# Constant products on TensorE between the steps of the last attention turn

## What was changed

Fourteen new units W0 to W13 stand in the last turn's plan, at steps 5.75, 6.75, ... 18.75: each behind all else that TensorE does in its step. Each does six products of constant tables, 128 x 128 by 128 x 512 in f16, into its bank. No engine empties it: TensorE itself signals the bank as free. The results are not used.

```diff
+WARM = {f"W{n}": (s + 0.75, None, None) for n, s in enumerate(range(5, 19))}
...
-LAST_AT = planned(LATE_PLAN, VALUES, LISTED, OUT, SUMS, ROUTE)
+LAST_AT = planned(dict(LATE_PLAN, **WARM), VALUES, LISTED, OUT, SUMS, ROUTE, list(WARM))
...
     def plan(self):
-        return PLAN if self.has_next else LATE_PLAN
+        return PLAN if self.has_next else dict(LATE_PLAN, **WARM)
...
+                elif u in WARM:
+                    for n in range(6):
+                        last = mm(bank[:, 0:4 * P], ident16, square16[:, 0:4 * P], start=True, stop=True)
+                    last.then_inc(unit_filled, 1)
+                    pe.sem_inc(unit_freed[t.bank(u)], 1)
+                    return
```

## The computation

```python
x = x + _L0_xattn_ref(ctx_1024, _layernorm(x), ...)   # layer norms, q, k (rotated), v, softmax, @ Wo
x = x + _L0_ffn_ref(_layernorm(x), ...)               # top 2 of 8 experts
# attention: keys and values from the context (256) and from the latents (256)
sim = jnp.einsum('bhid,bhjd->bhij', q, k); attn = jax.nn.softmax(sim, axis=-1)
out = jnp.einsum('bhij,bhjd->bhid', attn, v); out = out.reshape(b, m, INNER) @ Wo
# experts
scores = xf @ Wr + br
_, top_idx = jax.lax.top_k(scores, K)
h = jax.nn.gelu(jnp.einsum('td,edp->etp', xf, W1) + b1[:, None, :])
y = jnp.einsum('etp,epd->etd', h, W2) + b2[:, None, :]
out = jnp.einsum('te,etd->td', router_weights, y)
```

## Baseline

| what | value |
|---|---|
| median of 3 runs | 718.23 us (716.74 to 720.86) |
| profiled execution: time / span in the trace | 718.44 us / 716.3 us |
| TensorE matmul, busy share of the span | 86% |
| VectorE / ScalarE, busy share | 68% / 58% |
| mean granted TensorE clock | 0.947 of full |

### Profiler output for the unedited kernel

How to read it: one execution, slowest core, us unless ns; L and a number is a source line. 1 busy time by engine, 2 the same in 40 slices (tenths; PEclk the granted TensorE clock), 3 DMA queues, 4 the chain that set the end, 5 groups by cost and what they waited for, 6 DMA issues and landing times.

```text
span 716.3 us, 18314 instructions
## 1 busy us (share of the span) xinstructions
PE 618.0 (86%) x6327; PEld 487.1 (68%) x6328; DVE 483.6 (68%) x1171; ACT 414.8 (58%) x1028; POOL 160.7 (22%) x204
## 2 busy tenths in 40 slices
PE   1989999999999999999999655369999999999950
PEld 0657667676675775776766343269999999999950
DVE  4558568868778688688686756647566666666626
ACT  3377576575765766765757651045555555555527
POOL 2221311212202312112120000024333333333310
PEclk9999999999999999999999877569999999999995
DMA  8501011020020020100217210011111111111118
GB/s 280 174 31 59 1 41 36 1 74 3 1 75 1 2 75 2 43 33 1 74 35 280 77 38 29 15 39 44 44 51 51 44 44 52 50 45 44 51 63 318
DMA packets 28421, 43.38 MB, mean 61 GB/s; under 512 B 3833, under 2 KB 21057, under 8 KB 28353
## 3 DMA queue, kind: packets, MB, share of 16 engines
q1 hardware_dynamic: 23168, 31.69, 13.2%
q0 software_dynamic: 3840, 10.49, 4.6%
q10 hardware_dynamic: 1360, 0.53, 0.3%
HBM read 33.40 MB, written 9.44 MB: 60 GB/s over the span
## 4 chain that ended last, share of the span: by engine, by line
issue 51%; PE 31%; POOLq 12%; DMA 3%; DVE 2%; ACT 2%; DVEq 0%; SPq 0%; POOL 0%; ACTq 0%
PE psS L1293 11%; PE psO L1305 7%; PE proj L1305 7%; POOLq L551 5%; PE psT L1293 4%; POOLq L527 2%; PE proj L1281 1%; ACT weights L766 1%; POOLq L544 1%; POOLq L557 1%; DMA weights<-yrows 1%; POOLq L535 1%; POOLq L530 1%; DMA yrows<-early,yids 1%; DMA tables<-in_tables 1%
## 5 line engine op out<-in xcount | busy, mean ns | idle before, releaser
L1128 PE MATMUL proj<-weights 128*128 128x256 f16 (+1 forms) x960 | 139.8, 298 | 4.9 <-POOL weights L546 4.9
L699 ACT ACTIVATE early<-psS,negmax 128x512 f32<-128x512 f32 x128 | 88.2, 689 | 69.0 <-DVE negmax L972 68.2
L1128 PEld LDWEIGHTS proj<-weights 128*128 128x128 f16 x960 | 91.4, 99 | 44.4 <-issue 13.5
L694 ACT ACTIVATE early<-psT 128x512 f32<-128x512 f32 x128 | 76.2, 595 | 39.7 <-PE psT L1235 38.1
L741 ACT ACTIVATE early<-psS,b1cur 128x128 f32<-128x128 f32 x236 | 67.4, 370 | 39.3 <-PE psS L1293 39.3
L1235 PE MATMUL psT<-tables,early 128*128 128x128 f32 x512 | 82.4, 284 | 6.4 <-ACT early L694 5.8
L1293 PE MATMUL psS<-early 128*128 128x128 f16 x1416 | 87.5, 222 | 0.0
L972 DVE TENSOR_REDUCE negmax<-psS 128x1 f32<-128x512 f32 x128 | 81.9, 681 | 7.1 <-PE psS L1224 7.0
L1293 PEld LDWEIGHTS psS<-early 128*128 128x128 f16 x1416 | 83.0, 99 | 2.3 <-issue 0.3
L1235 PEld LDWEIGHTS psT<-tables,early 128*128 128x128 f32 x512 | 57.5, 143 | 34.8 <-issue 28.8
L1095 DVE TENSOR_SCALAR early<-early 128x512 f16<-128x512 f32 x78 | 34.3, 440 | 62.1 <-ACT early L741 56.8
(11 more groups left out here) (161 smaller groups left out, 942.2 us busy)
## 6 DMA issues: line engine op xcount, KB each, us to landing
stage<-in_W SPq DMA_DIRECT2D x24, 512.0 KB, 4.1
weights<-in_W SPq DMA_DIRECT2D x4, 1024.0 KB, 6.9
weights<-yrows SPq DMA_DIRECT2D x8, 512.0 KB, 7.5
xrows<-xhl SPq DMA_DIRECT2D x8, 256.0 KB, 2.3
out<-x_all SPq DMA_DIRECT2D x8, 256.0 KB, 3.9
x_all<-in_x SPq DMA_DIRECT2D x1, 1792.0 KB, 10.7
weights<-in_ctx SPq DMA_DIRECT2D x1, 1792.0 KB, 15.2
weights<-in_Wkv SPq DMA_DIRECT2D x2, 512.0 KB, 6.4
```

Of the source, the lines that this page charges most:

```text
L694: nc.scalar.activation(pT[:, j % 2, r], psT[i % TB][:], ACT.Copy).then_inc(pt_ready, 1)
L699: nc.scalar.activation(p[:, s % PB], psS[s % SB][:], ACT.Exp, bias=negmax[:, s:s + 1], accum_out=rowsum[:, t.parity, q, hh:hh + 1]).then_i ...
L1128: last = mm(out, left[:, a, c], right[:, b, c], start=(n == 0 and c == 0), stop=(n == 2 and c == KC - 1))
```

## Forecast, written ahead of the run

The prediction took TensorE, VectorE and ScalarE waiting for each other in a loop as the bound. About 10 us added, less up to 1.9 and about 1.5 us back, net about 7: 725.0 us, range 717.5 to 731.0.

## Measured

New time over old: 1.0101, so slower.

The changed kernel took 726.01 us (median, 724.53 to 726.91) against 718.59 us of the kernel before (716.74 to 720.86) in the same comparison. The ratio is 1.0101 with a 95% interval of 1.0075 to 1.0126: slower by about 7 us.

The account below looks back on a forecast made before the run.

Parts of the forecast that it names:

- A unit costs about 1.4 us at full clock and 2.8 at half: Each added unit's time on TensorE, taken from twelve like products in 2.76 us at full clock: about 1.4 us, half clock 2.8.
- Units in steps 7, 8, 14 and 15: In the last turn, TensorE waits anyway at these steps, so the units there were claimed to be hidden.
- Steps 5 and 6: Last turn, first two steps with units: claimed to add about 1.5 us.
- Steps 9 to 11: Last turn: three units, less slack and what a clock kept at full gives back, claimed to add 2.5 us.
- Steps 12 and 13: Last turn, behind a TensorE wait and so partly at half clock: claimed to add 3 us.
- Steps 16 and 17: Last turn: step 16's unit at half clock claimed to add 2.8 us, step 17 about 0.5 us.
- The last unit keeps the clock for the tail's output projection: Step 18's unit keeps TensorE busy until nearer the tail's output projection: claimed to give up to 1.9 us back.
- 1.5 us more elsewhere: Other work that keeps its clock, place not named: claimed to give about 1.5 us back.
- The strongest way to the other side: Clock full through waits, half-clock work twice as fast, some 7 us, most units hidden: near 714 us; faster by over 0.5%: 0.14.

## Review

### Why the prediction was right on the total and wrong on part of the way

The main cause of the measured 7 us (726.01 against 718.59 us): the added products run on TensorE in its fixed order, and five of the fourteen units (steps 5, 10, 11, 12 and 16) stand ahead of results that ScalarE or VectorE is already waiting for. With these five alone the kernel took 726.76 us against 717.98 for the kernel before, at least as slow as with all fourteen (726.01); with the other nine alone it took 719.99; with all fourteen cut to one product of 8 columns each, 717.60. The two worst are those of steps 12 and 16: moved a quarter of a step, from behind the values' product to ahead of it and so into TensorE's own wait, with every product kept, they left 719.45 us.

Point by point. "Lag" is how far a kernel had fallen behind the kernel before at some point of its trace, counted from ScalarE's copy of the transposes at step 4, ahead of the first unit; "copy" is that copy at a later step.

- *A unit costs about 1.4 us at full clock and 2.8 at half.* Measured 1.47, and 2.74 and 2.70. The Trainium skill, "TensorE: Matmul & The Clock Gate", section "Back-to-back issue gap", gives N/2.4 + 2.5 ns for the spacing of single products at full clock, 216 ns for 512 columns. The trace agrees: six such products take 1.47 us, and one alone lasts 0.38, so they are (1.47 - 0.38)/5 = 218 ns apart. The same section puts a sustained stream with weight loads at about 131 ns per product; the trace does not agree with that, and the measurement decides.
- *Units in steps 7, 8, 14 and 15, where TensorE waits anyway, are hidden.* Borne out: between the copies of step 6 and step 9 the lag grew by 0.1 us (from 1.41 to 1.51), and between the copy of step 13 and the values' product of step 16, which waits for VectorE's division, by nothing (5.36 and 5.37).
- *Steps 5 and 6: 1.5 us.* Measured 1.41.
- *Steps 9 to 11: 2.5 us.* Measured about 1.5 (2.98 at the routing scores less 1.51 at the copy of step 9). The units kept the clock at full here (1.00 against 0.57 in 398 to 402 us), which gave back more than the unit of step 9 takes: the lag fell from 1.51 to 1.27 us between the copies of steps 9 and 10, and ScalarE's wait there, which the prediction named at 1.05 us, became 0.81. And what passed the lag on was not ScalarE waiting for transposes, as the prediction had it, but VectorE's addition to the routing scores: it waited 1.56 us for TensorE, where it had not waited before, and from there to its division, for which TensorE waits, VectorE waited for no other engine. With the five units alone the clock was at half here (0.50 in 398 to 402 us) and the lag at the scores 3.98 us.
- *Steps 12 and 13: 3 us.* Measured 2.4 (5.36 less 2.98), all of it the unit of step 12 at half clock, 2.74 us; with the nine units, of which step 13's is one, ScalarE's wait for the transposes was the 0.76 us of the kernel before.
- *Steps 16 and 17: 3.3 us* (with it the terms add up to 10.3, which the prediction rounds to 10). Measured 2.0 (7.39 less 5.36): the unit's 2.70 us, less the transposes behind it at full clock and no longer at half.
- *The last unit keeps the clock for the tail's output projection, 1.9 us back, and 1.5 us more elsewhere.* This is the step that failed, in sign. The projection became slower, 6.70 us and not 5.69, and so did the tail's routing product, 1.85 and not 1.44; from step 17 to the tail's routing scores the lag grew from 7.39 to 9.26 us. The last unit ended at about 438.9 us and the clock stayed at full through two small products of the tail, but then TensorE waited 2.05 us for VectorE, and the clock fell in the slice at 444 us, within 1.3 us ahead of the projection's start at 445.23. It came back only in the slice at 451, about 6 us into the projection. Before, it had fallen at 432 us, in a long wait, was low in the small products too, and came back in the slice at 442 us, some 4 us into the projection. Holding the clock longer is not needed for this, though: with only the units of steps 5, 10, 11, 12 and 16 the clock fell some 4 us ahead of it, the small products ran at half clock, and it still took 6.65 us, with the clock back after about 6. So the last unit gave nothing back, and the tail lost 1.6 to 1.9 us in each of the four profiled executions with full products, whichever units they had, and nothing with products of 8 columns. The Trainium skill, the same page, section "What's actually happening", has half clock as the default and activity as what releases it; the traces agree (a granted clock of 0.50 after the wait, and 1.00 again from 452 us on, behind the projection's products). They show besides that a unit that ended at 438.9 us did not hold the clock until 445.23.
- *The strongest way to the other side: the clock stays at full through the waits, and the kernel ends near 714 us.* It did not: the clock fell in the slices at 410, 427 and 444 us, in waits of 3.63, 4.96 and 2.05 us, and the two values' products behind the longer two took 1.98 us each, as before. With the units of steps 12 and 16 moved into those two waits, the same products took 1.09 us.

So the added work in the turn cost less than forecast (7.4 us at step 17, against a sum of 10), nothing came back in the tail, where up to 1.9 us had been forecast to, 1.9 us were lost there instead, the 1.5 us for other work (for which the prediction names no row) do not show behind step 17, and the two errors met near the measured total. That the direction was right follows from the mechanism; that 725.0 lies within about 1 us of 726.01 is partly luck. Of the 9.3 us of lag, 8.9 reached the end of the span, and the profiled execution was 1.0 us ahead of that of the kernel before when the first unit began, for a reason that the runs do not show. The hope behind such units is not empty: two of them inside the waits made the lag shrink by 0.9 us each time. But as far as these runs go it is never more than the rest of them costs, with 719.45 us the best with full products, against 717.98.

Open is why the clock came back 1.5 to 2 us later in the output projection in all four kernels with full products (three with the clock falling shortly ahead of it, one with it falling 4 us ahead) than in the kernel before. Whether one more unit directly ahead of the projection would have held the clock was not tried.

### What to carry to other kernels

Products that only keep TensorE busy are not free because TensorE "has idle time": ask at each place what stands behind them in TensorE's own order and which engine is waiting for that. The place for them is ahead of the instruction that does the waiting; behind it, the two worst ran at half clock on the path (2.74 and 2.70 us), and a quarter of a step in the plan, for these two, was worth about 6 us. And a clock that is kept at full at one place can be at half in the next expensive one all the same (here 6.70 us for the output projection, with 5.69 before), so read the clock at the work that you want to speed up.

### What the runs showed of the hardware that was not expected

- Kernels with nearly the same work can meet the clock's return at quite different points. The same sixteen products of the output projection took 5.69 us before and 5.40 with one small product in each unit, where the clock came back 3.5 to 4 us into them. They took 6.70 us with all fourteen units, 6.65 with five and 6.63 with nine, where it came back about 6 us into them, and 6.43 with two units moved ahead, where it came back after about 5.5 us. How early the clock had fallen did not decide this: with the five it fell some 4 us ahead of the projection, with the fourteen under 1.3 us, for the same 6.7 us.
- The mean granted clock says little of the time: it was 0.951 in the profiled execution of the slower kernel and 0.947 in that of the kernel before.
